# Probabilities and normalised rows transposed in 32x32 blocks on VectorE and put together through DRAM, value products moved behind the second layer

**Trace summary.** One profiled execution on the slowest core, in us unless ns is written; L12 is line 12 of the kernel. 1 busy time (PEld: TensorE's weight loads), 2 busy tenths in 40 slices (PEclk: granted clock), 3 DMA queues, 4 the chain that ended last, 5 costly groups with the idle time before them and its releaser, 6 DMA issues.

```text
span 1596.2 us, 22214 instructions
## 1 busy us (share of the span) xinstructions
PE 1585.9 (99%) x8902; PEld 1299.4 (81%) x8902; DVE 791.3 (50%) x1246; ACT 728.5 (46%) x1073; POOL 123.0 (8%) x134
## 2 busy tenths in 40 slices
PE   9999999999999999999999999999999999999998
PEld 6788888888888888888888888888888888888887
DVE  6653735447363464634537354464634537354332
ACT  4653534436353453534436354453634536354342
POOL 1001010010100101001010100101001010100000
PEclk9999999999999999999999999999999999999999
DMA  9921010100101001010000101001010010100000
GB/s 381 349 95 41 13 34 26 34 20 7 47 13 34 26 8 40 13 34 26 22 28 10 47 13 34 26 8 40 13 34 26 8 40 13 37 24 1 14 1 14
DMA packets 29349, 67.73 MB, mean 42 GB/s; under 512 B 6326, under 2 KB 14734, under 8 KB 26510
## 3 DMA queue, kind: packets, MB, share of 16 engines
q1 hardware_dynamic: 29326, 67.41, 11.8%
HBM read 43.00 MB, written 12.86 MB: 35 GB/s over the span
## 4 chain that ended last, share of the span: by engine, by line
PE 97%; DMA 1%; SPq 1%; DVE 0%; ACT 0%; issue 0%; ACTq 0%
PE ffn_banks L455 81%; PE att_banks L631 3%; PE att_banks L611 3%; PE att_banks L578 3%; PE att_banks L595 2%; PE att_banks L621 2%; DMA h_bits<-in_h 1%; PE att_banks L641 1%; SPq L365 0%; PE ffn_banks L664 0%; ACT junk L696 0%; SPq L344 0%; PE ffn_banks L656 0%; DVE inexact L834 0%; PE att_banks L566 0%
## 5 line engine op out<-in xcount | busy, mean ns | idle before, releaser
L455 PE MATMUL ffn_banks<-a_hi,h_sb 128*128 128x512 f32 x1024 | 405.8, 396 | 0.0
L455 PE MATMUL ffn_banks<-b_hi,h_sb 128*128 128x512 f32 x1024 | 399.7, 390 | 0.0
L455 PE MATMUL ffn_banks<-a_lo,h_sb 128*128 128x512 f32 x1024 | 399.0, 390 | 0.0
L455 PE MATMUL ffn_banks<-b_lo,h_sb 128*128 128x512 f32 x1024 | 398.5, 389 | 0.0
L860 DVE TENSOR_TENSOR b_lo<-b_f,b_hi 128x512 fp32r<-128x512 f32 x128 | 87.2, 691 | 288.2 <-ACT b_hi L731 288.2
L455 PEld LDWEIGHTS ffn_banks<-a_hi,h_sb 128*128 128x128 f32 x1024 | 192.3, 188 | 44.7 <-issue 6.2
L730 ACT ACTIVATE a_f<-ffn_banks,vec 128x512 f32<-128x512 f32 x128 | 88.3, 690 | 301.7 <-PE ffn_banks L455 301.7
L455 PEld LDWEIGHTS ffn_banks<-b_lo,h_sb 128*128 128x128 f32 x1024 | 192.3, 188 | 39.4
L455 PEld LDWEIGHTS ffn_banks<-b_hi,h_sb 128*128 128x128 f32 x1024 | 192.3, 188 | 39.4
L455 PEld LDWEIGHTS ffn_banks<-a_lo,h_sb 128*128 128x128 f32 x1024 | 192.4, 188 | 38.5
L860 DVE TENSOR_TENSOR a_lo<-a_f,a_hi 128x512 fp32r<-128x512 f32 x128 | 94.6, 739 | 258.4 <-ACT a_hi L731 258.4
(11 more groups left out here) (101 smaller groups left out, 1713.7 us busy)
## 6 DMA issues: line engine op xcount, KB each, us to landing
h_bits<-in_h SPq DMA_DIRECT2D x8, 1024.0 KB, 19.2
h_sb<-h_bits SPq DMA_DIRECT2D x8, 1024.0 KB, 8.4
out<-out_sb SPq DMA_DIRECT2D x32, 256.0 KB, 2.0
x_in<-in_x SPq DMA_DIRECT2D x15, 512.0 KB, 3.6
ln_t<-in_x_t SPq DMA_DIRECT2D x14, 512.0 KB, 4.3
ln_rows<-ln_rows_dram SPq DMA_DIRECT2D x14, 512.0 KB, 3.8
w_bits<-in_w SPq DMA_DIRECT2D x3, 1024.0 KB, 12.1
w_sb<-w_bits SPq DMA_DIRECT2D x3, 1024.0 KB, 6.6
```

Of the source, the lines that this page charges most:

```text
L455: mm = nc.tensor.matmul(psum, left, right, start=(k == 0 and part == 0), stop=(k == rows - 1 and part == 1))
```

**Old kernel.**

| | before |
|---|---|
| median of 3 runs | 1598.47 us (1597.42 to 1599.63) |
| profiled execution, its own time | 1598.01 us |
| its span in the trace | 1596.2 us |
| TensorE (PE) busy | 1585.9 us, 99% of the span, 8902 products |
| PE's share of the chain that ended last | 97%, of which the network's products (L455) 81% |
| VectorE (DVE), ScalarE (ACT), GpSimd (POOL) busy | 50%, 46%, 8% |
| granted TensorE clock | 0.999 of full speed |
| DMA | 67.73 MB in 29349 packets, mean 42 GB/s |

**Reference program.**

```python
def attention(x, y):                      # x (32, 256, 256), y (32, 77, 256), H = 8, HD = 32
    q, k, v = heads(x @ Wq.T + bq), heads(y @ Wk.T + bk), heads(y @ Wv.T + bv)
    logits = einsum('bhqd,bhkd->bhqk', q, k) / sqrt(HD) + causal      # causal: -inf above the diagonal
    ctx = einsum('bhqk,bhkd->bhqd', softmax(logits), v)
    return merge_heads(ctx) @ Wo.T + bo

def ffn(x):                               # 256 -> 1024 -> 1024 -> 1024 -> 256
    h = silu(x @ w1.T * s1) * (x @ w2.T * s2)
    h = gelu(h @ h1.T * h1s)              # exact gelu
    h = gelu(h @ h2.T * h2s)
    return h @ w3.T * s3

x = x + attention(layernorm(x), ctx)
x = x + ffn(layernorm(x))
```

**Patch.** For every tile but the first, the steps PT (TensorE) and the TensorE part of T2 are taken out. DT transposes the probabilities of one sequence in 32x32 blocks on VectorE: two instructions for keys 0 to 63, one for the last 16 keys. MV writes these blocks to DRAM and reads them back, so that each block comes to stand on its keys' partitions; the value products read them there through a view with the rows in four parts. XW and XR do the same with the normalised rows, which VectorE transposes in blocks at the end of LN2A. T2 then copies from SBUF instead of PSUM. The value products stand behind L2's last step instead of behind its fifth, and O, CTX, LN2S and LN2A later by as much as that needs. Tile 0 keeps its transposes on TensorE. The declarations of the new semaphores are left out.

```diff
--- before.py
+++ after.py
@@ -57,10 +57,9 @@
 ORDER = [
     ("L1", 0), ("S", 0), ("MASK", 0), ("L1", 1), ("L1", 2), ("MAX", 0), ("S", 1), ("L1", 3), ("SUB", 0),
     ("L1", 4), ("L1", 5), ("L1", 6), ("L1", 7), ("L1E", 0),
-    ("EXP", 0), ("MASK", 1), ("MAX", 1), ("SUB", 1), ("EXP", 1), ("SOFT", 0), ("L2", 0), ("SOFT", 1), ("L2", 1),
-    ("L2", 2), ("PT", 0), ("PT", 1), ("L2", 3), ("PT", 2), ("PT", 3), ("L2", 4), ("PV", 0), ("PV", 1),
-    ("L2", 5), ("L2", 6), ("O", 0), ("CTX", 0), ("L2", 7),
-    ("L3", 0), ("LN2S", 0), ("L3", 1), ("L3", 2), ("LN2A", 0), ("LN1S", 0), ("L3", 3), ("L3", 4), ("ROWS", 0),
+    ("EXP", 0), ("MASK", 1), ("MAX", 1), ("SUB", 1), ("EXP", 1), ("SOFT", 0), ("DT", 0), ("L2", 0), ("SOFT", 1), ("DT", 1),
+    ("L2", 1), ("MV", 0), ("L2", 2), ("MV", 1), ("L2", 3), ("L2", 4), ("L2", 5), ("L2", 6), ("L2", 7), ("PV", 0), ("PV", 1),
+    ("L3", 0), ("L3", 1), ("O", 0), ("CTX", 0), ("LN2S", 0), ("L3", 2), ("LN2A", 0), ("XW", 0), ("LN1S", 0), ("XR", 0), ("L3", 3), ("ROWS", 0), ("L3", 4),
     ("L3", 5), ("LN1A", 0), ("L3", 6), ("T2", 0), ("L3", 7), ("Q", 0), ("L4", 0),
     ("L4", 1),
 ]
@@ -172,17 +171,20 @@
         out_sb, out_at = put("out_sb", [P, NQ, D])
         assert out_at == xln_at + 4 * NQ * D
         attn_t2, _ = put("attn_t2", [TK, H, TQ], at=xln_at)
-        ln1_t, _ = put("ln1_t", [P, KD, TILE])
+        ln1_t, ln1_at = put("ln1_t", [P, KD, TILE])
         x1_keep, _ = put("x1_keep", [P, NQ, D])
         ln1_rows, _ = put("ln1_rows", [P, 2, TILE], at=out_at)
 
-        k_t, _ = put("k_t", [P, HG, NB * TK])
+        k_t, k_at = put("k_t", [P, HG, NB * TK])
         v_sb, v_at = put("v_sb", [TK, NB, D])
+        blocks, _ = put("blocks", [P, 2, H * NB * 32], at=ln1_at)
+        tail_blocks, _ = put("tail_blocks", [P, H // 2 * NB * 32], at=k_at)
         ctx_sb, _ = put("ctx_sb", [P, KD, NB * TK], at=v_at)
 
 
         probs, probs_at = put("probs", [P, NQ, H * TK])
         heads_t, _ = put("heads_t", [P, KD, TILE], at=probs_at)
+        row_blocks, _ = put("row_blocks", [P, 4, KD, P], at=probs_at)
         x1, _ = put("x1", [P, NQ, D], at=probs_at + 2 * H * TK * 4)
         ring = [put(f"ring{i}", [P, P])[0] for i in range(2)]
         id32, _ = put("id32", [P, P])
@@ -211,6 +213,9 @@
         flag, _ = put("flag", [1, 1], I32)
 
         rows_dram = nc.dram_tensor("ln1_rows_dram", (2, TILE), F32, kind="Internal").ap()
+        blocks_dram = [nc.dram_tensor(f"blocks_dram{n}", (P, 2, H * NB * 32), F32, kind="Internal").ap() for n in range(NB)]
+        tails_dram = [nc.dram_tensor(f"tails_dram{n}", (P, H // 2 * NB * 32), F32, kind="Internal").ap() for n in range(NB)]
+        row_blocks_dram = nc.dram_tensor("row_blocks_dram", (P, 4, KD, P), F32, kind="Internal").ap()
         k_dram = nc.dram_tensor("k_later_dram", (P, HG, LATER), F32, kind="Internal").ap()
         v_dram = nc.dram_tensor("v_later_dram", (LATER, D), F32, kind="Internal").ap()
         k_dram_tiles = k_dram.rearrange("p m (t c) -> t p m c", c=NB * TK)
@@ ... @@
...
@@ -393,6 +401,34 @@
                         spill_values(range(0, 10))
                         sp.wait_ge(vx_done, (NCH + 1) // 2)
                         spill_values(range(10, NCH))
+                    if step == "MV":
+                        done = 2 * (NB * (t - 1) + n)
+                        sp.wait_ge(blocked, done + 1)
+                        sp.dma_start(blocks_dram[n], blocks[:]).then_inc(blocks_out, 16)
+                        sp.wait_ge(blocked, done + 2)
+                        sp.dma_start(tails_dram[n], tail_blocks[:]).then_inc(blocks_out, 16)
+                        if n == 0:
+                            sp.wait_ge(up_ready, KH * f + KH)
+                        else:
+                            sp.wait_ge(stored, 32 * f + 32)
+                        sp.wait_ge(blocks_out, 16 * done + 32)
+                        dst = (attn_t, attn_t2)[n][:].rearrange("k h q -> k (h q)").rearrange("k (r i) -> k r i", r=4)
+                        for c in range(2):
+                            src = blocks_dram[n][:, c, :].rearrange("(r k) i -> k r i", r=4)
+                            sp.dma_start(dst[32 * c:32 * c + 32], src).then_inc(blocks_back[n], 16)
+                        part = H * NB * 16
+                        for g in range(HG):
+                            src = tails_dram[n].rearrange("(r g k) i -> g k r i", r=4, g=HG)[g, 3:16]
+                            sp.dma_start(dst[64:TK, :, part * g:part * g + part], src).then_inc(blocks_back[n], 16)
+                    if step == "XW":
+                        sp.wait_ge(rows_blocked, t)
+                        sp.dma_start(row_blocks_dram, row_blocks[:]).then_inc(row_blocks_out, 16)
+                    if step == "XR":
+                        sp.wait_ge(row_blocks_out, 16 * t)
+                        for b_ in range(4):
+                            src = row_blocks_dram[:, b_].rearrange("(r f) k i -> f r (k i)", r=4)
+                            dst = row_blocks[32 * b_:32 * b_ + 32].rearrange("f r k i -> f r (k i)")
+                            sp.dma_start(dst, src).then_inc(row_blocks_back, 16)
                     if step == "CTX":
                         sp.wait_ge(pv_ready, NB * t)
                         if f is None:
@@ -571,8 +607,6 @@
                         if f is None:
                             pe.wait_ge(q_w_loaded, 16)
                             pe.wait_ge(t1_dve_done, 1)
-                        else:
-                            pe.wait_ge(ln2t_done, t)
                         for m in range(HG):
                             for k in range(KD):
                                 mm = nc.tensor.matmul(ab[:, m, :], wq_sb[:, k, m * P:(m + 1) * P], ln1_t[:, k, :],
@@ -601,7 +635,7 @@
                         if n == 0:
                             pe.wait_ge(s_copied, NB * t + NB)
                             pe.wait_ge(masked, NB * t + NB)
-                        if n == 1 and f is None:
+                        if n == 1:
                             pe.wait_ge(ln1t_done, 2)
                         if n == 2:
                             pe.wait_ge(pt_act_done, NQ * t + 2)
@@ -612,15 +646,20 @@
                                                      probs[:, n, column_of(h) * TK:(column_of(h) + 1) * TK], id32[:])
                         mm.then_inc(pt_ready, 1)
                     if step == "PV":
-                        if n == 0:
-                            pe.wait_ge(pt_act_done, NQ * t + NQ)
-                            pe.wait_ge(pt_dve_done, NQ * t + NQ)
+                        if f is not None:
+                            pe.wait_ge(blocks_back[n], 64 * t)
+                        elif n == 0:
+                            pe.wait_ge(pt_act_done, NQ)
+                            pe.wait_ge(pt_dve_done, NQ)
                         bank = (2, 0)[n]
+                        by_block = (attn_t, attn_t2)[n][:].rearrange("k h q -> k (h q)")\
+                            .rearrange("k (r g j h q) -> k g h j r q", r=4, g=HG, j=NB, h=4)
                         for g in range(HG):
                             for h in range(4):
+                                probs_t = (attn_t, attn_t2)[n][:, 4 * g + h, :] if f is None else by_block[:, g, h]
                                 mm = nc.tensor.matmul(ab[HD * h:HD * (h + 1), bank, g * TQ:(g + 1) * TQ],
                                                       v_sb[:, n, (4 * g + h) * HD:(4 * g + h + 1) * HD],
-                                                      (attn_t, attn_t2)[n][:, 4 * g + h, :], start=True, stop=True)
+                                                      probs_t, start=True, stop=True)
                         mm.then_inc(pv_ready, 1)
                     if step == "O":
                         pe.wait_ge(heads_done, NB * t + NB)
@@ -632,10 +671,9 @@
                                                       heads_t[:, k, j * P:(j + 1) * P], wo_sb[:, k, :],
                                                       start=(k == 0), stop=(k == KD - 1))
                         mm.then_inc(o_ready, 1)
-                    if step == "T2":
+                    if step == "T2" and f is None:
                         pe.wait_ge(ln_ready[1], t + 1)
-                        if f is None:
-                            pe.wait_ge(q_done, 2)
+                        pe.wait_ge(q_done, 2)
                         for k in range(KD):
                             for j in range(NQ):
                                 mm = nc.tensor.transpose(ab[:, k, j * P:(j + 1) * P], xln[:, j, k * P:(k + 1) * P], id32[:])
@@ -761,11 +799,9 @@
                         act.wait_ge(pt_ready, NQ * t + n + 1)
                         q0 = (n % 2) * P
                         pair = (2, 0, 2, 0)[n]
-                        if n == 2 and f is not None:
-                            act.wait_ge(stored, 32 * f + 32)
                         nc.scalar.copy((attn_t, attn_t2)[n // 2][:, 0:4, q0:q0 + P],
```

(45 more changed lines are left out.)

**Effect.** New time over old: 0.967, so faster.

The changed kernel takes 1545.81 us (1544.39 to 1546.44, 4 runs) against 1598.09 us (1597.42 to 1599.63, 4 runs): ratio 0.967, 95% interval 0.9654 to 0.9687. The traced spans are 1544.4 and 1596.2 us, 51.8 us apart.

What follows compares the result with a forecast made beforehand. TensorE was taken to bound the kernel: 1598.5 us, less 65.6 us of transposes leaving its queue, plus 5 us for waits, gives 1538 us, with 1530 to 1566 us as the range.

Steps and rivals of the forecast that it cites:

- That TensorE bounds the kernel and its removed work comes off the time: TensorE, busy 99% of the span and 97% of the last chain: what leaves its queue shortens the time.
- The sum of 65.6 us: Fifteen tiles after the first: two probability transpose groups of 1.75 us and row transposes of 0.87 us, 4.37 us a tile.
- That VectorE can take over the block transposes: VectorE, about half idle, loses PSUM copies and gains block transposes, about 1.7 us for the first row's.
- That the value products, behind the probabilities' path through DRAM, would have some 3 us in hand: Blocks back from DRAM at 689 us, second layer ending at about 692; a 512 KB transfer assumed to land after 3.6 us.
- That 5 us in all would be lost to waits, the likeliest being the query projection's rows: Next tile's row load queues behind the normalised rows' return, so its rows may be late; 5 us in all for waits.
- The strongest way to a slower kernel: Block transposes and transfers take twice their times; value products and query projection wait 5 us a tile: 1608 us; slower 0.06.

**Why the prediction was right, and where its size was off.**

The main cause of the gain: 600 transposes left TensorE's queue, and TensorE sets the time. In each of 15 tiles two groups of sixteen probability transposes (1.75 us each) and one group of eight row transposes (0.87 us) were pieces of the chain that ended last, 4.37 us a tile, 65.6 us in all. The kernel went from 1598.1 to 1545.8 us, 52.3 us less. With the one wait that the change brought removed by reordering alone, it took 1531.5 us, 67.0 us less than the 1598.5 of the kernel before beside it: the full price, and 1.4 us more that these rows don't explain.

Point by point:

- *That TensorE bounds the kernel and its removed work comes off the time* was right. The sum of 65.6 us was taken from pieces of the chain, which do not overlap. The instructions' own times would have misled: one transpose is listed at 272 ns, but sixteen take 1.75 us, 109 ns each.
- *That VectorE can take over the block transposes* was right: 0.65 us for 128x512 and 0.40 us for 128x256, 1.7 us a sequence as forecast, and VectorE is busy 54% of the span. The Trainium skill, "VectorE: DVE Perf Modes", The three transpose paths, says that VectorE transposes within 32x32 blocks only; that is why the blocks have to be put together elsewhere, and the 30 writes of 512 KB of the probabilities' blocks and their reads are that price. No run here tries larger blocks.
- *That the value products, behind the probabilities' path through DRAM, would have some 3 us in hand* was right in kind; it was about 5 us. The 512 KB write landed after 3.0 us instead of the 3.6 assumed.
- *That 5 us in all would be lost to waits, the likeliest being the query projection's rows* is the term that was mis-sized. It was put down without a sum behind it. The place was named rightly, and so was a part of the reason, that the rows' load queues behind the block transfers; the later statistics on VectorE, TensorE's own 0.87 us and the slower landing of the transfers were not in it. The size was 13 to 15 us: the time fell 13.3 us short of the 65.6, and the reordering gave 14.3 back. In the trace TensorE waited 11.1 us in 14 passes, and behind each pause the projection's piece was 3.70 us instead of 3.43, another 3.8 us. So some 52 us came off, against 60.6 forecast. That puts the time at 1545.8 us where 1538 was forecast, inside the range of 1530 to 1566.

What made the wait. The rows of the next norm pass through a 4 KB write and a 512 KB load. Before, the projection had 3.7 us to spare over that path. The change took 2.2 us by its order (1.30 us of row transposes ahead of the statistics on VectorE, and 0.87 us less of TensorE work ahead of the projection), and in the pass of the budget some 2.7 us by transfers: the load was issued 4.06 us behind the write instead of 2.01, and took 4.45 us instead of 3.8. That pass is at the upper end: by the medians of 14 passes the load was issued 3.18 us behind the write instead of 1.96, and took 4.9 us instead of 3.8, 2.3 us together. By this budget neither part alone would have used up the 3.7 us; only the transfers were taken out alone. With the transfers of the row blocks left out the kernel took 1531.1 us, with 0.7 to 1.7 us to spare in each pass; with the statistics and rows put ahead of the blocks, 1531.5 us; with the row transposes back on TensorE, 1544.9 us and no wait. The rival, that the output projection in its later place makes the rows late, is ruled out as the cause by itself by that last run, which has the late place and no wait. Beside the row blocks the later places do count a little, some 1.8 us: with the row part of the change alone the kernel took 1588.9 us, 3.4 us short of the gain of 13.05 (15 x 0.87) that the row transposes were worth; with the late places of the value products and the output projection added, 1590.1 us, 5.2 us short. Hence the row half of the change gave nothing in the order it was made in: without it the kernel is as fast (1544.9 against 1545.8 us).

The transfers' part is itself of two kinds. With the four block reads in the DMA queue between the write and the load, the load is issued 2.4 to 2.5 us behind the write at the least, and it lands after 4.8 to 4.9 us in the median instead of 3.8. The rest depends on the order in which the DRAM tensors are declared: with the row blocks' tensor declared first and nothing else changed the kernel took 1537.8 us, 8.0 us less, the write landed after 2.0 us in the median instead of 3.2, and the load was issued 2.4 to 3.1 us behind it instead of 2.7 to 4.1. The mechanism behind it is open, and that the tensors' place in DRAM is what counts is an inference: no trace shows their places, and only two orders were tried.

The strongest way to a slower kernel, transposes and transfers at twice their times, did not occur: the transposes took the forecast 1.7 us, and the 512 KB writes 3.0 and 2.6 us where 3.6 was assumed. Only the reads of the row blocks were that slow, 4.5 us in the median for 128 KB each where a 256 KB transfer had taken 2.0, and TensorE never waited for them.

**What to carry to other kernels.**

Price work that leaves a full engine by its pieces in the chain of waits, not by its instructions' times. Then list every short path to that engine that shares a queue or another engine with the new work, and write down its spare time: here 3.7 us of spare in a pass met about 5 us of delays, none above 2.1 us, and 14 us went over 14 passes. Put the small transfers that something waits for, and the work that feeds them, ahead of large ones with time to spare; that reordering, on VectorE and in the DMA queue together, was worth 14.3 us, more than the 13 us that the row transposes had taken on TensorE.

**What the runs showed of the hardware.**

- A 4 KB write to DRAM landed 1.9 us (median) after its issue by itself and 3.2 us with block transfers around it. The Trainium skill, "DMA: Bandwidth & Descriptors", Latency and other measured facts, says that the completion of a transfer to HBM takes longer under high load; 1.9 and 3.2 us agree, but with the same transfers around it and one tensor declared earlier the write took 2.0 us, so the load alone does not make the difference.
- Declaring one internal DRAM tensor earlier changed the time by 8.0 us, with the same instructions and bytes.
- A TensorE group that starts after a short pause adds 0.27 us to the chain beyond the pause (3.70 against 3.43 us for eight products), at a granted clock of 1.0 in both. About 0.1 us is its first product (697 against 592 ns); the rest is the overlap with the product before it, which the pause takes away.
- Mean DMA traffic nearly doubled (42 to 79 GB/s) and the network's 128x512 products on TensorE did not become slower: 389 to 398 ns in the mean of each group, before and after.
